# Flamingo block with routed experts: order of loads and placement, single-group statistics, interleaved row stores, late maxima on ScalarE

## The edit

- Loads: x comes in eight single groups, alternating with the context; the expert weights are two large transfers where there were sixteen. The small weights and the two gates move to ScalarE's queue; the bias `bq` and the gates are loaded as rows of one partition and are spread by small matmuls.
- The first layer norm's statistics are made group by group: groups 3 and 4 in turn 0, groups 5 and 6 in turn 1, group 7 in turn 2. Before, groups 4 and 5 were one unit in turn 1, and groups 6 and 7 one in turn 2.
- The prefix count of a group stands one turn later on TensorE. VectorE's scaling of logits, residuals and places are interleaved in another order; the first stage's table is split between turns 6 and 7.
- For groups 5 to 7 VectorE makes the negated row maximum alone, and ScalarE adds it as the bias of four small exponentials.
- GpSimd sends the rows of groups 6 and 7 between the stores of the first expert tiles. The routing of the last groups and the last stage's table each stand one tile later.

```diff
@@ -195,20 +196,21 @@
-        h_ps = [bank_q, bank_p, banks_v[:, 0, :], banks_v[:, 1, :]]
+        h_ps = [bank_q, banks_v[:, 0, :], banks_v[:, 1, :], bank_p]
@@ -275,40 +278,22 @@
...
-def load_x(i):
-    g0, g1 = STATS1[i]
-    sp.dma_start(x_all[:, g0 * GT:g1 * GT, E:XW], x_tok[:, g0 * GT:g1 * GT, :]).then_inc(x_in[i], 16)
+def load_x(g):
+    sp.dma_start(x_all[:, group(g), E:XW], x_tok[:, group(g), :]).then_inc(x_in[g], 16)
-def load_expert(e):
-    sp.dma_start(w1_sb[:, e * F:(e + 1) * F], W1.rearrange("e p f -> p e f")[:, e, :]
-                 ).then_inc(expert_w_in, 16)
-    sp.dma_start(w2_sb[:, e * F:(e + 1) * F].rearrange("p (c d) -> p c d", d=D),
-                 W2.rearrange("e (c p) d -> p (e c) d", p=P)[:, e * FC:(e + 1) * FC, :]
-                 ).then_inc(expert_w_in, 16)
 load_x(0)
 sp.dma_start(wq_sb[:], Wq).then_inc(fold_w_in, 16)
 load_ctx(0)
-load_x(1)
-sp.dma_start(gates[:, 0:1], g_xattn.partition_broadcast(P)).then_inc(gates_in, 16)
-sp.dma_start(gates[:, 1:2], g_ffn.partition_broadcast(P)).then_inc(gates_in, 16)
-sp.dma_start(wr_sb[:], Wr).then_inc(route_w_in, 16)
-load_ctx(1)
-load_x(2)
-load_ctx(2)
-load_x(3)
-load_ctx(3)
-load_x(4)
-load_ctx(4)
-load_ctx(5)
-load_x(5)
-load_ctx(6)
-load_ctx(7)
-for e in range(E):
-    load_expert(e)
+for g in range(1, NG):
+    load_x(g)
+    load_ctx(g)
+sp.dma_start(w1_sb[:].rearrange("p (e f) -> p e f", f=F), W1.rearrange("e p f -> p e f")
+             ).then_inc(expert_w_in, 16)
+sp.dma_start(w2_sb[:].rearrange("p (c d) -> p c d", d=D), W2.rearrange("e (c p) d -> p (e c) d", p=P)
+             ).then_inc(expert_w_in, 16)
@@ -347,24 +333,17 @@
-def rstd1(i):
-    g0, g1 = STATS1[i]
-    mean, var, rstd, shift, std = (mv1[:, g0 * GT:g1 * GT, c:c + 1] for c in range(5))
-    pool.wait_ge(ln1_stats, i + 1)
-    nc.gpsimd.tensor_tensor(rstd, var, minus_half[:, 0:(g1 - g0) * GT].unsqueeze(2), ALU.pow
-                            ).then_inc(rstd1_ready, 1)
-def norm1(i):
-    g0, g1 = STATS1[i]
-    mean, var, rstd, shift, std = (mv1[:, g0 * GT:g1 * GT, c:c + 1] for c in range(5))
-    pool.wait_ge(rstd1_ready, i + 1)
-    pool.wait_ge(mean_negated, i + 1)
+def rstd1(g):
+    mean, var, rstd, shift, std = (mv1[:, group(g), c:c + 1] for c in range(5))
+    pool.wait_ge(ln1_stats, g + 1)
+    nc.gpsimd.tensor_tensor(rstd, var, minus_half[:].unsqueeze(2), ALU.pow).then_inc(rstd1_ready, 1)
+    pool.wait_ge(rstd1_ready, g + 1)
+    pool.wait_ge(mean_negated, g + 1)
     nc.gpsimd.tensor_tensor(shift, mean, rstd, ALU.mult).then_inc(norm1_ready, 1)
     nc.gpsimd.tensor_tensor(std, var, rstd, ALU.mult).then_inc(std1_ready, 1)
 nc.gpsimd.memset(ones_b[:], 1.0)
 rstd1(0)
-norm1(0)
 pool.wait_ge(zeroed, 2)
@@ -441,11 +406,38 @@
+pool.wait_ge(ids_ready, 1)
+for g in range(NG - 2):
+    pool.wait_ge(rstd2_ready, g + 1)
+    pool.wait_ge(placed, g + 1)
+    scatter_rows(g, 0)
+    scatter_rows(g, 1)
+    scatter_rows(g, 2)
+    rstd2(g + 2)
+    scatter_rows(g, 3)
+pool.wait_ge(rstd2_ready, NG)
+pool.wait_ge(placed, NG - 1)
+scatter_rows(NG - 2, 0)
+for t in range(1, GT):
+    scatter_rows(NG - 2, t)
+    scatter_tile(t - 1)
+scatter_tile(GT - 1)
+pool.wait_ge(placed, NG)
+for t in range(GT):
+    scatter_rows(NG - 1, t)
+    scatter_tile(GT + t)
+for j in range(2 * GT, FFN_TILES):
+    scatter_tile(j)
         @block.scalar
         def _(act):
 act.dma_start(wk_sb[0:KD, :], Wk).then_inc(fold_w_in, 16)
 act.dma_start(wk_sb[KD:KA, :], bk.rearrange("(a d) -> a d", a=1)).then_inc(fold_w_in, 16)
-act.dma_start(bq_col[:], bq.rearrange("(d a) -> d a", a=1)).then_inc(fold_w_in, 16)
+act.dma_start(bq_row[:], bq.rearrange("(a d) -> a d", a=1)).then_inc(fold_w_in, 16)
+act.dma_start(wr_sb[:], Wr).then_inc(route_w_in, 16)
+act.dma_start(gates[:, 0:1], g_xattn.rearrange("(a d) -> a d", a=1)).then_inc(gates_in, 16)
+act.dma_start(gates[:, 1:2], g_ffn.rearrange("(a d) -> a d", a=1)).then_inc(gates_in, 16)
 act.dma_start(wv_sb[0:KD, :], Wv).then_inc(value_w_in, 16)
@@ -503,9 +495,16 @@
 def exp_scores(g):
-    act.wait_ge(shifted_ready, g + 1)
     after(act, probsT_done, g - 2)
-    nc.scalar.activation(probs[g % 2][:], shifted[g % 2][:], ACT.Exp).then_inc(probs_ready, 1)
+    if g < BIASED:
+        act.wait_ge(shifted_ready, g + 1)
+        nc.scalar.activation(probs[g % 2][:], shifted[g % 2][:], ACT.Exp).then_inc(probs_ready, 1)
+    else:
+        act.wait_ge(max_done, g + 1)
+        for t in range(GT):
+            last = nc.scalar.activation(probs[g % 2][:, t, :], s_ps[:, t, :], ACT.Exp,
+                                        bias=rowmax[:, t:t + 1])
+        last.then_inc(probs_ready, 1)
@@ -518,8 +517,8 @@
 copy_ctxT(0)
-act.wait_ge(gates_in, 32)
-nc.scalar.activation(tanh_gates[:], gates[:], ACT.Tanh).then_inc(gates_ready, 1)
+act.wait_ge(gates_spread, 1)
+nc.scalar.activation(tanh_gates[:], gates_ps, ACT.Tanh).then_inc(gates_ready, 1)
 copy_xnT(0)
@@ -535,22 +534,24 @@
         copy_ctxT(2)
-    if live(k - 2):
-        exp_logits(k - 2)
     if live(k + 1):
         copy_qT(k + 1)
     copy_probsT(k)
+    if live(k - 2):
+        exp_logits(k - 2)
     if live(k + 2):
         copy_xnT(k + 2)
     if live(k + 3):
         normalise1(k + 3)
-act.wait_ge(expert_w_in, 16 * 2 * E)
-for j in range(DEEP):
-    copy_w1(j)
+act.wait_ge(expert_w_in, 16 * 2)
+copy_w1(0)
+copy_w1(1)
+exp_logits(NG - 2)
 nc.scalar.activation(gelu_table[:], tanh_gates[:], ACT.Gelu)
+copy_w1(2)
+copy_w1(3)
 for j in range(FFN_TILES):
-    if j == 3:
-        exp_logits(NG - 2)
+    if j == 4:
         exp_logits(NG - 1)
@@ -617,6 +614,10 @@
     dve.wait_ge(scores_done, g + 1)
+    if g >= BIASED:
+        after(dve, probs_ready, g - 1)
+        nc.vector.tensor_reduce(rowmax[:], s_ps, AX.X, ALU.max, negate=True).then_inc(max_done, 1)
+        return
     nc.vector.tensor_reduce(rowmax[:], s_ps, AX.X, ALU.max).then_inc(max_done, 1)
@@ -870,81 +864,98 @@
     if live(k - 1):
-        residual_first(k - 1)
+        sums(k - 1)
     softmax_shift(k)
-    if live(k - 2):
-        scale_logits(k - 2)
     if live(k - 3):
         place_of_group(k - 3)
-    if live(k - 2):
-        bias_logits(k - 2)
+    if live(k - 1):
+        sums_ready(k - 1)
+        residual(k - 1, 0)
     if live(k - 3):
         place_rows(k - 3)
     if k - 2 in STAGE_AT:
         copy_counts(STAGE_AT[k - 2])
     if live(k - 1):
-        residual_second(k - 1)
+        residual(k - 1, 1)
+    if live(k - 2):
+        scale_logits(k - 2)
+    if live(k - 1):
+        residual(k - 1, 2)
+    if live(k - 2):
+        bias_logits(k - 2)
+    if live(k - 1):
+        residual_last(k - 1)
+    if k == NG - 1:
+        sum_tiles(0)
+        pass_experts(0)
+        place_tiles(0)
     if k == 0:
         normalise(2, 0, GT)
-    if k < 3:
-        layer_stats1(k + 3)
+        layer_stats1(3)
+        layer_stats1(4)
     choose_and_stats(k - 2, k - 1)
-    if k - 2 in STAGE_AT:
-        count_tiles(STAGE_AT[k - 2])
-        sum_tiles(STAGE_AT[k - 2])
-        pass_experts(STAGE_AT[k - 2])
-        place_tiles(STAGE_AT[k - 2])
+    if k == 1:
+        layer_stats1(5)
+        layer_stats1(6)
+    if k == 2:
+        layer_stats1(7)
+    if k == NG - 2:
+        count_tiles(0)
+sums(NG - 1)
+sums_ready(NG - 1)
+residual(NG - 1, 0)
+residual(NG - 1, 1)
+place_of_group(NG - 3)
+scale_logits(NG - 2)
+residual(NG - 1, 2)
+place_rows(NG - 3)
+bias_logits(NG - 2)
+copy_counts(1)
+residual_last(NG - 1)
 normalise_tile(0)
 normalise_tile(1)
-residual_first(NG - 1)
+choose_and_stats(-1, NG - 1)
 copy_transposed(0)
-residual_second(NG - 1)
-scale_logits(NG - 2)
-place_of_group(NG - 3)
-copy_counts(1)
-bias_logits(NG - 2)
-place_rows(NG - 3)
 copy_transposed(1)
 normalise_tile(2)
-choose_and_stats(-1, NG - 1)
+choose_and_stats(NG - 2, -1)
 copy_transposed(2)
 normalise_tile(3)
 take_tiles(0)
 copy_transposed(3)
 normalise_tile(4)
 count_tiles(1)
-sum_tiles(1)
 copy_transposed(4)
 normalise_tile(5)
 normalise_tile(6)
+sum_tiles(1)
+place_of_group(NG - 2)
 pass_experts(1)
+place_rows(NG - 2)
 place_tiles(1)
-scale_logits(NG - 1)
-bias_logits(NG - 1)
 for j in range(FFN_TILES):
     residual2(j)
     if j == 0:
-        choose_and_stats(NG - 2, -1)
+        scale_logits(NG - 1)
+        bias_logits(NG - 1)
+    if j == 1:
         take_tiles(1)
-    if j == 1:
+    if j == 2:
         choose_and_stats(NG - 1, -1)
-    if j == 2:
-        place_of_group(NG - 2)
-        place_rows(NG - 2)
-    if j == 3:
+    if j == 4:
         copy_counts(2)
         place_of_group(NG - 1)
         place_rows(NG - 1)
-    if j == 4:
+    if j == 5:
         count_tiles(2)
-    if j == 5:
+    if j == 6:
         sum_tiles(2)
-    if j == 6:
+    if j == 7:
         pass_experts(2)
-    if j == 7:
+    if j == 8:
         find_last_rows()
-    if j == 8:
+    if j == 9:
         place_tiles(2)
@@ -989,7 +1000,10 @@
     pe.wait_ge(ctxT_copied, g + 1)
-    after(pe, shifted_ready, g - 1)
+    if g <= BIASED:
+        after(pe, shifted_ready, g - 1)
+    else:
```

(112 more changed lines are left out.)

## The computation

```python
def layernorm(x):
    return (x - mean(x)) / sqrt(var(x) + 1e-5)

# x: (64, 64, 128), ctx: (64, 64, 64), float32; 4,096 tokens
q = layernorm(x) @ Wq + bq
k, v = ctx @ Wk + bk, ctx @ Wv + bv
x = x + tanh(g_xattn) * softmax(q @ k.T) @ v          # per batch of 64 rows

h = layernorm(x)
route = sigmoid(h @ Wr + br)                          # 8 experts
chosen = argmax(route, axis=1)
y = gelu(h @ W1[chosen]) @ W2[chosen]                 # 128 -> 512 -> 128
x = x + tanh(g_ffn) * y * max(route, axis=1)
```

## The kernel as it stood

| | before |
|---|---|
| device time, median of 3 runs | 168.77 us (168.47 to 184.16) |
| the profiled execution: device time, span | 169.5 us, 167.4 us |
| mean granted TensorE clock, share of full speed | 0.944 |
| PE busy | 143.8 us (86%) |
| DVE (VectorE) busy | 100.2 us (60%) |
| POOL (GpSimd) busy | 91.5 us (55%) |
| ACT (ScalarE) busy | 82.2 us (49%) |
| chain that ended last | PE 54%, issue 15%, DVE 11%, POOL 10% |

### Its profile

The page is one execution under the profiler, slowest core; times in us unless marked ns, Lnnn a source line. Parts: engine busy times, 40 slices in busy tenths (PEclk is TensorE's granted clock), DMA queues, the critical chain, the costliest instruction groups (busy, mean ns, idle before and its releaser), DMA issues.

```text
span 167.4 us, 4400 instructions
## 1 busy us (share of the span) xinstructions
PE 143.8 (86%) x1343; PEld 129.1 (77%) x1343; DVE 100.2 (60%) x543; ACT 82.2 (49%) x161; POOL 91.5 (55%) x137
## 2 busy tenths in 40 slices
PE   6479999867999999587948999999999999999900
PEld 6278977657587778476947999999999999999900
DVE  0732679898567889879994587643544544444200
ACT  0303469582478731384782555465465466662200
POOL 3503350924657788586700677777777745554440
PEclk9999999997599999879996999999999999999985
DMA  4399999700100111154124112255551110010000
GB/s 115 86 281 272 313 335 332 195 2 0 38 32 32 50 34 53 33 113 113 36 51 91 40 52 66 65 137 137 132 145 36 46 36 31 31 35 21 7 2 0
DMA packets 23769, 15.19 MB, mean 91 GB/s; under 512 B 7225, under 2 KB 21692, under 8 KB 23748
## 3 DMA queue, kind: packets, MB, share of 16 engines
q1 hardware_dynamic: 21024, 10.59, 25.6%
q0 software_dynamic: 2272, 4.27, 7.6%
q10 hardware_dynamic: 452, 0.07, 0.2%
HBM read 10.12 MB, written 5.26 MB: 92 GB/s over the span
## 4 chain that ended last, share of the span: by engine, by line
PE 54%; issue 15%; DVE 11%; POOL 10%; DMA 3%; POOLq 1%; SPq 1%; DVEq 0%
PE banks_o L1145 20%; PE banks_v L1136 9%; PE bank_p L1136 5%; PE bank_q L1136 4%; POOL mv L354 3%; PE bank_x L1128 3%; POOL scratch L404 2%; PE banks_v L1004 2%; PE bank_q L987 2%; PE banks_o L1028 2%; DMA scratch<-rows,row_at 1%; DVE rows L662 1%; DMA tok<-scratch 1%; PE bank_p L1017 1%; PE bank_x L972 1%
## 5 line engine op out<-in xcount | busy, mean ns | idle before, releaser
L404 POOL DMA_INDIRECT scratch<-rows,row_at x32 | 31.4, 983 | 23.8 <-DVE row_at L641 16.5
L1145 PE MATMUL banks_o<-w_sb,hT 128*128 x312 | 42.3, 281 | 0.3 <-issue 0.3
L1145 PEld LDWEIGHTS banks_o<-w_sb,hT 128*128 128x128 f32 x312 | 38.7, 195 | 0.9 <-issue 0.5
L854 DVE SCALAR_TENSOR_TENSOR tok<-banks_o,tok 128x128 f32<-128x128 f32 x39 | 13.7, 350 | 32.7 <-PE banks_o L1145 32.7
L440 POOL DMA_INDIRECT out_dram<-tok,token_at x22 | 21.5, 978 | 15.4 <-DVE tok L854 12.8
L467 ACT COPY w_now<-w_sb 128x512 f32 x39 | 23.6, 612 | 6.4 <-issue 6.4
L1136 PE MATMUL banks_v<-toknT,w_now 128*128 128x128 f32 x152 | 20.2, 276 | 0.0
L354 POOL TENSOR_TENSOR mv<-mv,minus_half 128x4 f32<-128x4 f32 (+1 forms) x6 | 7.4, 1227 | 22.6 <-DVE mv L577 22.6
L440 POOL DMA_INDIRECT out_dram<-tok x17 | 16.7, 980 | 5.2 <-issue 3.4
L1136 PEld LDWEIGHTS banks_v<-toknT,w_now 128*128 128x128 f32 x152 | 18.5, 192 | 0.0
L518 ACT ACTIVATE hT<-banks_v 128x512 f32<-128x512 f32 x19 | 11.3, 596 | 14.0 <-PE banks_v L1136 13.9
(11 more groups left out here) (174 smaller groups left out, 271.9 us busy)
## 6 DMA issues: line engine op xcount, KB each, us to landing
w_sb<-in_L_ffn_W_dram SPq DMA_DIRECT2D x16, 256.0 KB, 6.0
tok<-scratch SPq DMA_DIRECT2D x39, 66.0 KB, 2.1
x_all<-in_x_dram SPq DMA_DIRECT2D x4, 256.0 KB, 5.1
ctx<-in_ctx_dram SPq DMA_DIRECT2D x8, 128.0 KB, 5.3
x_all<-in_x_dram SPq DMA_DIRECT2D x2, 512.0 KB, 5.4
scratch<-pad_rows SPq DMA_DIRECT2D x1, 528.0 KB, 7.6
scratch<-rows,row_at POOLq DMA_INDIRECT x32, 2.3
out_dram<-tok,token_at POOLq DMA_INDIRECT x22
```

The source lines that it names most:

```text
L404: nc.gpsimd.indirect_dma_start(out=scratch, out_offset=bass.IndirectOffsetOnAxis(ap=row_at[:, g * GT + t:g * GT + t + 1], axis=0), in_=row ...
L854: nc.vector.scalar_tensor_tensor(out=tok[j][:, 0:D], in0=y_ps[j % 2], scalar=tok[j][:, SCALE:TOKEN], in1=tok[j][:, 0:D], op0=ALU.mult, op1 ...
L1145: last = nc.tensor.matmul(y_ps[j % 2], hT[j % DEEP][:, c * P:(c + 1) * P], w2_sb[:, bass.ds(w_at[j] + c * D, D)], start=(c == 0), stop=(c ...
```

## On the chip

The edit saved 5.6% of the run time.

| | before | after |
|---|---|---|
| device time, median of ten executions | 168.92 us | 158.94 us |
| ratio | | 0.9435, 95% interval 0.9392 to 0.9478 |
| the profiled execution: device time, span | 169.5 us, 167.4 us | 160.9 us, 158.9 us |
| mean granted TensorE clock | 0.944 | 0.958 |
| PE, DVE, ACT, POOL busy | 143.8, 100.2, 82.2, 91.5 us | 138.7, 99.4, 83.4, 93.5 us |

The change makes the kernel 10.0 us faster by the medians and 8.5 us by the spans of the two traces. Of thirteen executions of the changed kernel the traced one took 160.9 us, nine took 158.5 to 159.5 us at a mean granted clock of 0.950 to 0.967, and three took 161.4 to 162.5 us at 0.949 or 0.950; the ratios leave such slow executions out, the medians do not.

The account below looks back on a forecast made before the run. The prediction took TensorE to bound the expert stage, its matmuls unchanged, so gains had to come from start, attention loop and hand-over. Gains less small costs summed to 3 to 6 us, from 168.8 to 164.0 us, range 160.0 to 168.5.

Parts of the forecast that it names:

- Turn 2: Attention loop: TensorE's 2.1 us wait for the count of group 0 goes, VectorE's work is only spread; gain 1 to 2 us.
- Turn 3: Behind the stall: the clock's fall to 0.62 costs 3.2 us and mostly comes back if idleness brings it; gain 1 to 3 us.
- The start: Before turn 0: TensorE's 2.7 us wait for router weights shrinks through earlier loading and folding matmuls ahead; gain 1.5 to 2.5 us.
- The hand-over: Attention to experts: routing work both ahead of and behind VectorE's late copies of transposed tiles; 1 us either way.
- the last table: Last stage: its table comes one tile later and its rows wait between stores; cost up to 1 us.
- The rival that I feared: Last 22 tiles: late rows and table starve TensorE, clock falls; cost near 6 us, total 172 us; slower by over 2%: 0.07.

## Afterwards

### Why the prediction was wrong

I forecast 164.0 us with a range of 160.0 to 168.5, and the kernel takes 158.94 us. The direction was right, and so were the mechanisms of the stall and of the clock behind it; the sizes of turn 2 and of the start were too small, and the cause I gave for the start was wrong. A gain of 3 to 6 us was summed where the traces show 8.5 and the medians 10.0. The three gains alone, 1.5 to 2.5, 1 to 2 and 1 to 3 us, add up to 3.5 to 7.5 us, so the sum was low even for its own terms.

**The main cause.** TensorE no longer stands still for VectorE in turn 2 and so no longer pays for it in turn 3. Before, VectorE made eight tiles of layer norm statistics, 2.6 us of work, ahead of the routing of group 0, and TensorE waited for that routing in order to count places; turns 2 and 3 took 8.9 and 9.05 us. Now they take 5.7 and 6.6 us, 5.7 us less. With both the places of the statistics and those of the counts put back in the changed kernel, the two turns took 9.5 and 9.3 us. The statistics put back alone cost 4.1 us, the counts put back alone 2.5 us by the medians (by the traces 5.4 us lost in turns 2 to 6 and 2.8 us won back behind them). Both parts work on the same wait, one from each side: with no first-layer-norm statistics ahead of the routing in turn 2 it is ready earlier, and the count one turn later lets TensorE start the next scores without it. The kernel before, VectorE and TensorE at the end of turn 2 (start us, us, engine, line, what; in brackets the wait before it and for whom):

```profile
33.76 1.65 DVE L564 BATCH_NORM_STATS2 stats<-x_all 128x6 f32<-128x128 f32 x8
35.44 0.64 DVE L572 BATCH_NORM_AGGREGATE mv<-stats 128x2 f32<-128x6 f32 x8
...
38.31 0.17 DVE L736 TENSOR_TENSOR so_far<-so_far,group_sum 128x8 bf16<-128x8 bf16 x1
```

```profile
33.73 0.68 PE L1017 MATMUL bank_p<-ident,probs 64*64 64x64 f32 x16 [0.83 <-ACT probs L508]
...
38.54 0.19 PE L1048 MATMUL bank_p<-onehot,before 128*128 128x32 bf16 x1 [2.08 <-DVE so_far L736]
```

**Turn 2, forecast 1 to 2 us, measured 3.3.** This step failed: I took only the wait for the count (2.1 us) and left off part of it because VectorE stays full. All of the turn's excess over a turn without a stall, 8.9 - 5.7 us, was to be had: the 2.1 us, another wait of 0.8 us in the same turn, for ScalarE's exponentials, which I had not priced, and 0.2 us of the count's own matmuls, which moved on to turn 3. In the whole of turn 2 TensorE was busy for 6.03 of 8.94 us before and for 5.69 of 5.69 us after. VectorE was indeed still nearly full (5.25 of 5.69 us), but its late work no longer had TensorE behind it. What removed the 0.8 us was not tried alone; ScalarE stood there behind a normalisation that had waited 2.2 us for GpSimd's part of the statistics of eight tiles, which the change makes for four tiles at a time.

**Turn 3, forecast 1 to 3 us, measured 2.5.** This was right, and its cause is shown without any part of the change: nine useless matmuls in the idle stretch of the kernel before kept the clock at 1.00 where it had been 0.62, turn 3 took 5.89 us, and the kernel took 165.48 us against 168.77. The Trainium skill (TensorE: Matmul & The Clock Gate, What's actually happening) says that "the default state is throttled, and activity releases the throttle"; the traces agree, with 0.62 over the 9 us behind the idle stretch of the kernel before and 1.00 where that stretch was filled.

**The start, forecast 1.5 to 2.5 us, measured 4.0.** This step failed in its cause as well as its size: I put the gain down to the router weights coming sooner, by their place on a queue, and capped it by TensorE's wait for them. With the gates loaded as rows the place does nothing: with these loads back behind the second group of x the kernel took 159.05 us. Neither do the filler matmuls: with six more of them it took 158.49 us. What delayed the weights was the form of the loads ahead of them. With the two gates loaded as broadcasts of one number to 128 partitions, the weights took 5.4 us to land in place of 3.0, TensorE waited 2.4 us for them, and the kernel took 163.14 us, 4.1 us more than with the gates as rows of one partition in the same places; the traces of these two kernels show only 1.0 us of it in the start. TensorE's use of the router weights and its first projection, before and below it after:

```profile
9.53 0.57 PE L1065 MATMUL banks_o<-wr_sb,averaging 128*128 128x8 f32 x2 [2.66 <-DMA wr_sb<-in_L_ffn_Wr_dram]
...
15.00 1.30 PE L987 MATMUL bank_q<-xnT,wqk_sb 128*128 128x512 f32 x2
```

```profile
6.94 0.57 PE L1083 MATMUL banks_o<-wr_sb,averaging 128*128 128x8 f32 x2
...
9.84 2.05 PE L998 MATMUL bank_q<-xnT,wqk_sb 128*128 128x512 f32 x2
```

The weights are used 2.6 us sooner, as much as the whole wait. From there to the projection it takes 2.9 us in place of 5.5, and from the projection to turn 0 4.2 us in place of 3.1. The part of the start beyond the wait is not settled. The matmuls that fold the weights now run ahead of the wait instead of behind it; this was not undone alone. The start also varies: four kernels with the same instructions up to turn 0 began it between 12.27 and 14.06 us. The Trainium skill (DMA: Bandwidth & Descriptors, Rules for kernel authors) says of transfers under 64 KB that one pays mostly overhead; the trace after agrees, with 2.8 us for the 4 KB of router weights where the 256 KB of one group of x took 4.5 us in the median. The 5.6 us that the same 4 KB took before are not their size.

**The hand-over, forecast 1 us either way, and up to 1 us of cost for the last table; measured 1.3 us of cost.** The size is not safe: it is the difference of two traces, and four kernels that agree in all behind turn 0 differ by 1.4 us from turn 7 on. In the changed kernel the first expert tile's matmuls begin 14.1 us behind the start of turn 7, before 10.7 us. The stretches after, around that place (from:to and length in us; busy us and instructions of TensorE, its weight loads, VectorE, ScalarE and GpSimd; granted clock, DMA share, GB/s):

```profile
58.00:62.00 4.00, 3.56 (x48) 3.06 (x46) 3.36 (x19) 1.94 (x7) 3.25 (x4) 1.00 0.11 36
62.00:66.00 4.00, 0.48 (x11) 0.24 (x7) 3.69 (x26) 1.14 (x2) 2.96 (x3) 1.00 0.41 97
66.00:70.00 4.00, 1.16 (x4) 0.90 (x5) 3.27 (x19) 2.74 (x5) 2.97 (x4) 0.64 0.62 138
70.00:74.00 4.00, 4.00 (x20) 4.00 (x20) 2.96 (x19) 1.66 (x3) 3.03 (x3) 0.51 0.15 52
```

Between 62 and 70 us TensorE is busy for 1.64 of 8 us and VectorE for 6.96, with the routing of group 5 and what follows it; the first stage's table, finished at 62.3 us, stands ahead of that routing. The clock falls to 0.51 behind this stretch. The pattern of turn 2 has moved here. Two waits of the kernel before are gone in return. TensorE waited 2.0 us in turn 7 for ScalarE's exponentials, a wait that I had not priced. And the routing of group 6 stood between expert tiles: between 84 and 88 us TensorE was busy for 1.68 of 4 us. After the change its largest waits behind turn 7 are 2.8 us for the count and 2.1 us for the first tile. The rival that I feared, the last 22 tiles starved by late rows, did not come: from 102 to 110 us, where these tiles begin, TensorE is busy for 7.12 of 8 us with one wait of 0.9 us, and from 110 to 150 us for 39.9 of 40.

**What stays open.** The medians differ by 10.0 us and the profiled executions by 8.6 us (169.5 and 160.9). The traced execution of the changed kernel was 2.0 us longer than the median and that of the kernel before 0.6 us, so the traces understate the gain by 1.4 us; where that lies was not seen. The late maxima on ScalarE, the split of the expert weights' load and the stores interleaved with the rows were not tried alone.

### What to carry to other kernels

Where one engine waits for another in a loop, price the stall by the whole excess of the turn, not by one named wait, and add the turn behind it if the granted clock falls there; a run with useless matmuls in the idle stretch tells the two prices apart for one line of code. When a small load lands late, look at the form of the loads ahead of it on its queue before its own place: two numbers loaded once and spread by a matmul of 0.6 us did not hold up the load behind them, and the same numbers broadcast by their loads made it land 2.4 us later. Work whose result isn't needed at once can stand one turn later; here that was worth 2.5 us, and making its input sooner 4.1 us, each taken by what its loss cost.

### What the runs showed of the hardware beyond that

At the start TensorE's matmuls can take twice as long while the profile's clock column shows 1.00: up to 12 us all slices of the changed kernel read 1.00, and its first projection took 2.05 us for two matmuls. In the kernel with the prefix counts put back, whose instructions are the same up to there, they took 1.10 us; its timeline of PE:

```profile
7.82 0.61 PE L970 MATMUL bank_s<-ident 128*128 128x128 f32 x4
8.75 1.10 PE L998 MATMUL bank_q<-xnT,wqk_sb 128*128 128x512 f32 x2 [0.32 <-ACT xnT L472]
9.69 0.60 PE L991 MATMUL bank_x<-ident,ctx 128*65 128x128 f32 x4
```

Turn 0 began 1.8 us earlier there. The matmuls' own durations have to be read beside the clock column in the first stretch of a trace.
